# Half of a last addition made in PSUM by identity products, in a Mamba and mixture-of-experts layer

## The edit

TensorE takes over the last addition for the first two tiles of each group (256 columns). It multiplies the identity by `final`, which holds the sum of three terms, into PSUM, and later adds the identity times `last_results` to the same place. Between the two it repeats the first product of the last group twelve times. ScalarE squares and scales these tiles out of PSUM, and its scaled result goes to `final` for the store. VectorE's last addition covers the other two tiles of each group. The final loads now increment the semaphores that the loads of x had used, so the waits on them are for 32. The renamings of the semaphores are left out below.

```diff
+        first_half_added = sem("first_half_added")
-        late_loaded = [[sem(f"late_loaded{i}_{g}") for g in range(NQ)] for i in range(2)]
+        late_loaded = [[sem(f"late_loaded{g}") for g in range(NQ)], tiles_loaded]
...
+        def sum_psum(g):
+            return psum[:, g, 0:TPC // 2 * D_MODEL]
...
+            pe.wait_ge(rows_out_ready, FFN_TILES)
+
+            def add_up(g, rows, first):
+                t = TPC * g
+                return nc.tensor.matmul(sum_psum(g), ident[:, :], rows[:, t:t + TPC // 2, :].rearrange("p j d -> p (j d)"),
+                                        start=first, stop=not first, skip_group_check=True)
+
+            for g in range(GROUPS):
+                pe.wait_ge(results_added, 2 * GROUPS + g + 1)
+                add_up(g, final, True)
+            for _ in range(12):
+                add_up(GROUPS - 1, final, True)
+            for g in range(GROUPS):
+                pe.wait_ge(late_loaded[1][g], 32)
+                add_up(g, last_results, False).then_inc(first_half_added, 1)
...
             def square_results(g):
-                act.wait_ge(all_added, g + 1)
+                act.wait_ge(first_half_added, g + 1)
...
-                    nc.scalar.activation(squares[:, g % 2 * TPC // 2 + j, :], final[:, t, :], ACT.Square, scale=D_MODEL ** -0.5,
+                    nc.scalar.activation(squares[:, g % 2 * TPC // 2 + j, :], sum_psum(g)[:, j * D_MODEL:(j + 1) * D_MODEL], ACT.Square, scale=D_MODEL ** -0.5,
                                          accum_out=sum_squares2[:, t:t + 1]).then_inc(early_squared, 1)

             def normalize(g):
                 act.wait_ge(rstd2_ready, g + 1)
-                for t in range(TPC * g, TPC * g + TPC // 2):
-                    nc.scalar.activation(final[:, t, :], final[:, t, :], ACT.Identity, scale=rstd[:, t:t + 1]).then_inc(out_ready, 1)
+                for j in range(TPC // 2):
+                    t = TPC * g + j
+                    nc.scalar.activation(final[:, t, :], sum_psum(g)[:, j * D_MODEL:(j + 1) * D_MODEL], ACT.Identity, scale=rstd[:, t:t + 1]).then_inc(out_ready, 1)
...
             def add_last(g):
-                tiles = slice(TPC * g, TPC * (g + 1))
+                tiles = slice(TPC * g + TPC // 2, TPC * (g + 1))
                 dve.wait_ge(results_added, 2 * GROUPS + g + 1)
-                dve.wait_ge(late_loaded[1][g], 16)
+                dve.wait_ge(late_loaded[1][g], 32)
                 nc.vector.tensor_tensor(final[:, tiles, :], final[:, tiles, :], last_results[:, tiles, :], ALU.add).then_inc(all_added, 1)
```

More of the change, by code:

```diff
@@ L283, in layer_program @@
         pads_made = sem("pads_made")
-        w_in_x_loaded = sem("w_in_x_loaded")
+        w_in_tiles_loaded = sem("w_in_tiles_loaded")
         first_tap = sem("first_tap")
         first_bc_cast = sem("first_bc_cast")
-        x_loaded = [sem(f"x_loaded{q}") for q in range(NQ)]
+        tiles_loaded = [sem(f"tiles_loaded{q}") for q in range(NQ)]
         w_in_loaded = sem("w_in_loaded")
@@ L458, in _ @@
             for q in range(NQ):
-                sp.dma_start(x_tok[:, TPC * q:TPC * (q + 1), :], x_rows[:, TPC * q:TPC * (q + 1), :]).then_inc(x_loaded[q], 16)
+                sp.dma_start(x_tok[:, TPC * q:TPC * (q + 1), :], x_rows[:, TPC * q:TPC * (q + 1), :]).then_inc(tiles_loaded[q], 16)
                 if q == 0:
@@ L584, in turn_x @@
             def turn_x(q):
-                pe.wait_ge(x_loaded[q], 16)
+                pe.wait_ge(tiles_loaded[q], 16)
                 if q >= 2:
@@ L635, in _ @@
             warm(2)
-            pe.wait_ge(w_in_x_loaded, 16)
+            pe.wait_ge(w_in_tiles_loaded, 16)
             project_x()
@@ L1050, in _ @@
             step = Tally()
-            act.dma_start(w_in_sb[:, 0:D_INNER], W_in[:, 0:D_INNER]).then_inc(w_in_x_loaded, 16)
+            act.dma_start(w_in_sb[:, 0:D_INNER], W_in[:, 0:D_INNER]).then_inc(w_in_tiles_loaded, 16)
             act.dma_start(channel_sb[:, :, :], channel_values).then_inc(vectors_loaded, 16)
@@ L1489, in _ @@
             gp.wait_ge(conv_rows_loaded, 16)
-            gp.wait_ge(w_in_x_loaded, 16)
+            gp.wait_ge(w_in_tiles_loaded, 16)
             nc.gpsimd.tensor_tensor(w_conv[:, :, :], conv_rows_sb[:, :, :],
```

## What the kernel has to compute

```python
def _L0_ffn_ref(x, w_g, c_fc, c_proj):
    ...
    logits = xf @ w_g
    topv, topi = jax.lax.top_k(logits, TOP_K)        # TOP_K = 2 of 8 experts
    ...
    h = jax.nn.gelu(jnp.einsum('ecd,edh->ech', exp_batches, c_fc), approximate=False)
    exp_out = jnp.einsum('ech,ehd->ecd', h, c_proj)
    out = jnp.einsum('nec,ecd->nd', cb, exp_out)
    return out.reshape(B, T, D)
x = L0_attn_x
x = _layernorm(x + _L0_attn_ref(x, ...), axis=-1)
x = _layernorm(x + _L0_ffn_ref(x, ...), axis=-1)     # the change is in this last line
return x
```

## Where the time went without the edit

| what | value |
| --- | --- |
| median of 3 runs | 375.26 us (374.19 to 375.45) |
| time of the profiled execution | 375.58 us |
| span in its trace | 373.8 us |
| TensorE, busy | 290.7 us (78%) |
| VectorE, busy | 286.2 us (77%) |
| ScalarE, busy | 225.2 us (60%) |
| GpSimd, busy | 259.8 us (69%) |
| granted TensorE clock, mean | 0.916 |

### One profiled run, no edit

The page is one execution under the profiler, slowest core; times in us unless marked ns, Lnnn a source line. Parts: engine busy times, 40 slices in busy tenths (PEclk is TensorE's granted clock), DMA queues, the critical chain, the costliest instruction groups (busy, mean ns, idle before and its releaser), DMA issues. The chain is left out here.

```text
span 373.8 us, 5855 instructions
## 1 busy us (share of the span) xinstructions
PE 290.7 (78%) x1768; PEld 222.4 (60%) x1768; DVE 286.2 (77%) x477; ACT 225.2 (60%) x474; POOL 259.8 (69%) x225
## 2 busy tenths in 40 slices
PE   8797899686887758967854799777659999999700
PEld 6445456554775444756743474334549999999700
DVE  2699889999999799999889899995656434333755
ACT  1858988869967595867676756793502332333305
POOL 4607589977988889978889997896275555455512
PEclk9999999999999986978687699999898999999955
DMA  7061069655244443531132257101216322002773
GB/s 237 7 228 58 2 212 266 196 155 176 86 148 106 146 154 103 194 121 57 61 101 80 77 148 234 35 8 50 74 43 174 105 67 61 29 21 83 206 224 114
DMA packets 36847, 43.42 MB, mean 116 GB/s; under 512 B 3958, under 2 KB 27387, under 8 KB 36816
## 3 DMA queue, kind: packets, MB, share of 16 engines
q1 hardware_dynamic: 33392, 37.85, 33.4%
q0 software_dynamic: 2304, 4.24, 3.4%
q10 hardware_dynamic: 1120, 0.97, 0.8%
HBM read 30.64 MB, written 12.79 MB: 116 GB/s over the span
## 5 line engine op out<-in xcount | busy, mean ns | idle before, releaser
L1534 POOL TENSOR_TENSOR product<-state,c_wide 128x1024 f32<-128x1024 f32 x62 | 146.2, 2362 | 39.0 <-DVE state L1785 25.7
L1143 ACT ACTIVATE psum<-dt,a_neg 128x512 f32<-128x512 f32 x86 | 57.6, 684 | 32.7 <-DVE state L1785 31.4
L735 PE MATMUL psum<-ident,product 128*128 128x128 f32 x384 | 55.1, 291 | 16.6 <-POOL product L1534 16.4
L1785 DVE TENSOR_TENSOR_SCAN state<-psum,drive 128x512 f32<-128x512 f32 x50 | 59.8, 1215 | 4.3 <-ACT psum L1143 4.0
L735 PEld LDWEIGHTS psum<-ident,product 128*128 128x128 f32 x384 | 46.9, 150 | 27.0 <-POOL product L1534 23.4
L1434 ACT ACTIVATE u<-psum 128x512 f32<-128x512 f32 x40 | 23.9, 597 | 59.9 <-PE psum L1008 43.4
L1756 DVE TENSOR_TENSOR drive<-dtu,psum 128x1024 f32<-128x1024 f32 x45 | 54.1, 1203 | 3.8 <-PE psum L699 3.8
L1785 DVE TENSOR_TENSOR_SCAN state<-psum,carry,drive 128x512 f32<-128x512 f32 x40 | 50.5, 1274 | 0.2
L1617 POOL DMA_INDIRECT slot_rows<-sent,scatter_at x32 | 33.4, 1045 | 14.5 <-DVE sent L1918 7.5
L1670 POOL DMA_INDIRECT result_rows<-state,result_at x24 | 23.3, 969 | 23.7 <-DVE state L2065 21.5
L2065 DVE TENSOR_SCALAR state<-psum,tags 128x128 f32<-128x128 f32 x32 | 11.2, 350 | 34.8 <-PE psum L1020 34.8
(11 more groups left out here) (303 smaller groups left out, 624.1 us busy)
## 6 DMA issues: line engine op xcount, KB each, us to landing
c_wide<-c_rows SPq DMA_DIRECT2D x32, 512.0 KB
slot_rows<-blank SPq DMA_DIRECT2D x8, 325.0 KB, 4.7
c_wide<-slot_rows SPq DMA_DIRECT2D x8, 325.0 KB, 3.2
result_rows<-zeros SPq DMA_DIRECT2D x8, 256.0 KB, 5.1
late_rows<-zeros SPq DMA_DIRECT2D x8, 256.0 KB
c_wide<-result_rows SPq DMA_DIRECT2D x8, 256.0 KB
x_tok<-in_x SPq DMA_DIRECT2D x4, 256.0 KB, 5.6
c_wide<-late_rows SPq DMA_DIRECT2D x4, 256.0 KB, 3.7
```

Source lines behind the costliest of these rows:

```text
L735: last = nc.tensor.matmul(y_part(j, d), product[:, i, d, j * P:(j + 1) * P], ident[:, :], is_transpose=True, start=False, stop=True, skip_ ...
L1143: nc.scalar.activation(psum[:, A_BANK + d, :], dt[:, q % 2, d, :], ACT.Exp, scale=a_neg[:, n:n + 1]).then_inc(decay_ready, 1)
L1534: nc.gpsimd.tensor_tensor(product[:, U % PRODUCTS, :, :], state[:, U % RING, :, :], wide, ALU.mult).then_inc(product_ready, 1)
L1785: nc.vector.tensor_tensor_scan(state[:, U % RING, d, :], decay, rows, before, ALU.mult, ALU.add).then_inc(scanned, 1)
```

## Expected

The prediction took the kernel's tail as its bound: the first square 4.3 us late behind TensorE's repeats, then squares 0.2 to 0.3 us closer together, in sum 4.1 us slower, 379.4 us, range 377.8 to 382.4 us.

## Measured

The kernel now needs 0.87% more time.

| | before | after |
| --- | --- | --- |
| median of 16 runs | 375.16 us | 378.76 us |
| lowest to highest | 374.19 to 377.58 us | 376.24 to 381.49 us |
| profiled execution | 375.58 us | 380.49 us |
| its span | 373.8 us | 378.8 us |
| granted clock, mean | 0.916 | 0.926 |

The ratio after to before is 1.0087, with a 95% interval of 1.0057 to 1.0117: the change costs 0.9%, about 3.3 us by the ratio and 3.6 us between the medians. The profiled execution of after is one of the longer ones, so it is read for where the time goes, not for how much it is in the median.

A forecast was written before the change was run, and what follows sets the result against it.

The forecast's parts named there:

- a chain of load, completed sum, square, root and scale: In the tail: after the last loads land, four groups pass through square, root and scale on ScalarE and VectorE.
- repeated additions lie on the path: On TensorE in the tail: twelve repeats precede the completing additions and every square, taking about 5.8 us, to 366.8 us.
- their price of about 0.43 us at full clock: On TensorE: one fp32 addition, two records of 256 columns, takes about 0.43 us at full clock.
- its own prices: On TensorE: one addition costs about 0.43 us at full clock and up to 0.85 us at half clock.
- The delay of the first square: On ScalarE: first completed sum ready near 367.2 us, where the square had started at 362.87 us; 4.3 us late.
- What the rest of the tail gives back: On ScalarE: squares run 0.2 to 0.3 us closer together up to group 3, not waiting for VectorE.
- The time of 379.4 us: Whole kernel: 4.1 us slower, range 377.8 to 382.4 us, with a chance of 0.92 for slower.
- a clock that never returned: TensorE's clock in the tail: if it never returned, the loss would be 8 us; no chance of its own given.
- The strongest way to a faster kernel: In the tail: repeats almost over when the last loads land, then about 374.3 us; chance of faster 0.05.

## Afterwards

### Why the prediction was right, and which terms were off

The main cause of the loss is that twelve repeated products stand in TensorE's order between the first additions and those that complete the sums; in the profile they were still running when the last loads landed. They delay ScalarE's first square from 0.73 us to 5.53 us behind that landing. Without the repeats and with all else of the change kept, the kernel took 374.71 us, beside 375.24 us for the kernel before; with them it took 378.76 us, beside 375.16 us for the kernel before.

- That the end is set by a chain of load, completed sum, square, root and scale was right.
- That repeated additions lie on the path was right, and so was their price of about 0.43 us at full clock: with the repeats moved ahead, the twelve took 5.45 us at a granted clock of 1.00, 0.45 us each. The forecast had the repeats from 361.0 to 366.8 us, two or so at half clock and the rest at full. By its own prices, two at 0.85 us and ten at 0.43 us, that is 6.0 us and not 5.8 us. In the profile the row of three first additions and twelve repeats begins at 359.29 us at half clock, and the clock is back at about 363.8 us. At these prices the first additions end at about 361.8 us, a little over two repeats run at half clock, and the completing additions start at 368.07 us. That is 6.2 us, begun 0.8 us later because a load of the third term came later in that execution.
- The delay of the first square was mis-sized: 4.3 us were forecast, and 5.53 - 0.73 us is 4.8 us against the landing.
- What the rest of the tail gives back was mis-sized the other way, and its reason did not hold. The forecast had 0.2 to 0.3 us in all, because ScalarE's squares no longer wait for VectorE. From the first square to the last scaling it was 7.68 us before and 6.83 us after, 0.85 us less. ScalarE still waits: its squares of the last two groups stand behind scalings, whose roots need VectorE's variances. What shrank is VectorE's addition, from 0.69 us to 0.43 us, and it lies on the path in each of groups 1, 2 and 3. By an estimate from these figures that is 0.8 us; the forecast counted about one of the three. The other kernels agree: 6.82 us and 6.83 us with the halved addition, 7.68 us with the whole one.
- The errors in the delay and in what is given back cancel by luck: 4.80 - 0.85 us is 3.95 us from the landing to the last scaling, where 4.1 us were forecast.
- The time of 379.4 us lies 0.6 us above the median. The runs reach from 376.24 to 381.49 us. With the moment at which the clock returns, the same repeats take more or less time, and the mean granted clocks fit this: 0.938 to 0.947 in the four shortest executions, 0.925 to 0.935 in the four longest. But the last loads' landing moves too, by 3 us among the profiles of all kernels, and how the spread divides between the two is not shown.
- For a clock that never returned the forecast said 8 us. By its own prices it is about 9 us: twelve repeats and one addition at 0.85 us each from 361.0 us end at 372.05 us, 9.2 us behind the first square of before, less the 0.2 to 0.3 us. The runs did not come to that.
- The strongest way to a faster kernel was that the repeats would be nearly over at the landing, for which about 374.3 us was forecast. They were not. With them moved ahead, into TensorE's pause, they are over by then, and the profile is 0.90 us shorter from the landing to the last scaling than before. But the kernel took 375.2 us, ratio to before 0.9973 with an interval of 0.9941 to 1.0005, so not even then is it shown to be faster.
- That the products might slow loads or other engines by running at all was no part of the sum, and no run shows such a cost: with as many products beside the unchanged tail the kernel took 375.66 us, ratio 1.001 (0.9971 to 1.0048).

The repeats brought a clock of 1.00 for the four completing additions. What that was worth on the path can be read from two other profiles. With the repeats moved ahead, at 1.00, the first square came 0.69 us behind the landing; without repeats, at 0.50, it came 1.21 us behind, and from there on the two tails took the same time. So by these profiles at most 0.52 us was to be had, and the repeats gave up 4.3 us (5.53 - 1.21 us) at the same place.

### What to carry to other kernels

Products that are there to hold TensorE's clock belong ahead of the point where real data may arrive, and not between it and the product that waits. TensorE took its products in program order here, so what was left of the repeats at the landing was added whole to the wait. Price them at the pace of both clocks, and ask first how much of the work that they speed up is on the path: here 0.52 us was, and the kernel without any was no slower than the one with them moved ahead.

Half of an operation moved to another engine shortens the path by what the first engine no longer does, less what the way over the other adds. Here the tail behind the first square was 0.85 us shorter, and the first square came 0.04 us earlier at full clock and 0.48 us later at half clock. Neither kernel is shown to be faster than before by its times: the ratios were 0.9973 (0.9941 to 1.0005) with the repeats moved ahead and 0.998 (0.9944 to 1.0016) without them.

### What was not expected of the hardware

The clock changed at quite different moments in kernels whose TensorE did the same up to about 353 us. In the changed kernel it was still granted at 0.99 between 355 and 357 us, after TensorE had been idle since 353.3 us, and 0.50 from 357 us. In the kernel before, idle since 353.2 us, it fell at about 355.5 us, and the mean of 355 to 357 us was 0.62. So the fall came 3.7 us behind the last product in the one and 2.2 us behind it in the other. The return came at about 363.8 us with twelve repeats. With six repeats it was 0.50 in one stretch and 0.99 in the next around 361 us; with none it was 0.50 until about 365.4 us. The view of stretches of the kernel with six:

```profile
360.00:361.00 1.00, 1.00 (x4) 0.83 (x3) 0.03 (x1) 0.00 (x0) 0.00 (x0) 0.50 0.50 145
361.00:362.00 1.00, 1.00 (x6) 0.86 (x6) 0.00 (x0) 0.00 (x0) 0.00 (x0) 0.99 1.09 323
```

And of the kernel with none:

```profile
363.00:365.00 2.00, 1.97 (x5) 1.05 (x4) 1.33 (x8) 1.14 (x9) 1.27 (x2) 0.50 0.24 68
365.00:367.00 2.00, 0.64 (x2) 0.00 (x0) 1.86 (x9) 1.49 (x9) 0.83 (x1) 0.89 0.30 93
```

There the clock came back as the last addition was ending, and shortened next to nothing. The Trainium skill, in "TensorE: Matmul & The Clock Gate", Part 1, states that the monitor behind the clock runs free of the kernel's start, so that the moment of the change varies from run to run. The moments above do vary, as that would have it; but they come from different kernels, one execution of each, so they do not show it for one kernel.
